# Empty neighbour slots read 128 spaced rows of zeros in place of one

## The chip, the core and the metric

One core of a Trainium2 chip runs the whole kernel. Its engines are TensorE (PE, matrix products and transposes; PEld is its weight load), VectorE (DVE), ScalarE (ACT), GpSimd (POOL, which also issues the indirect DMAs) and SyncE (SP, which issues the plain DMAs). Each runs its own instructions in order and waits for the others by semaphores. All DMAs run on the core's 16 DMA engines. The metric is the device time of one execution in microseconds (us).

## The reference

The input x is 8 graphs of 1024 nodes with 128 features; adj holds a sparse 0/1 adjacency matrix for each. Four layers follow, each added to x after a layer norm: a graph layer that takes the maximum over neighbours, a mixture of 8 experts (two of them for each node), masked attention with 8 heads, and a second mixture of 6 experts. The change is in the first layer alone:

```python
mask = A != 0
scores = jnp.where(mask, -jnp.arange(N), -inf)
vals, idx = jax.lax.top_k(scores, S)          # S = 25: the first 25 neighbours of each node
feats = X[idx], or -inf where the slot has no neighbour
agg = feats.max(over the slots)
agg = maximum(agg, 0) where degree <= S
out = relu(concat([X, agg]) @ W + b)
```

X is the layer norm of x. A node of degree below 25 has empty slots, and the maximum with 0 is then taken anyway. The graphs are drawn so that early nodes have many neighbours and late ones few: the fullest of the first 128 nodes has 61 to 68, of the last 128 none more than 8.

## The kernel before

The kernel works on graphs in a software pipeline. A pass carries four graphs at once, each in another stage: search and gather for the graph three ahead of the attention, the first mixture for the one two ahead, attention scores for the one ahead, and attention and the second mixture for the graph itself. The order of all steps is written out by hand in tables of step names (ORDERS), one table for each of the 12 passes (four that fill the pipeline, four alike, four that empty it), and every engine walks through the same list and does its part of each step. There is no planner.

A graph's nodes are 8 tiles of 128, one node per partition. The steps of the first layer for tile t are these:

- load_adj.t (SyncE, L749): 512 KB of adjacency into one of two places.
- deg.t and class.t (ScalarE, TensorE): counts neighbours and says whether the fullest row of the tile needs 8, 16 or 25 slots.
- find.t (VectorE, `find`): score = (adjacency not 0) * countdown, where countdown is 1024 minus the column; the eight largest scores are taken by max, more by match_replace and max; slot_idx = 1024 - score (L953), so that a neighbour n has index n, and an empty slot with score 0 has index 1024.
- gather.t (GpSimd, `search`): waits for the indices (L651), and from the third tile on for the maximum over the tile two before, whose half of the buffer G it fills. Then one indirect DMA for each slot (L818): 128 rows of 512 bytes, one for each partition, from the DRAM tensor `table` into G.
- pmax.t (VectorE, `pool_max`): waits for all gathers of the tile (L647), folds the slots by max (L973, L976), then with the floor, and tells GpSimd (L990) that the half of G is free.

`table` has 1025 rows: 1024 for the normed nodes, stored anew for each graph by store_x (SyncE, L739), which waits for the last maximum over the graph before, and one row of zeros, stored once at the start from a zeroed part of `tmp` (L689). VectorE has pmax in its row of work beside attention's row maxima (L1258), so a wait at L647 holds all that comes later there. GpSimd's other work is the scatter (L846) and collection (L862) of the first mixture's rows by indirect DMAs from and to `xs_dram` and `ys_dram`; it drains before a scatter and before a graph's first gather. SyncE's loads of weights, adjacency and masks run on the same 16 DMA engines.

Of the kernel before, what the change touches and what calls it, by code (L numbers as in the profile page):

```python
# [23 lines left out]
GRAPHS, NODES, C = 8, 1024, 128  # L24
P = 128
# [3 lines left out]
SLOTS = 25  # L29
TOP = 32  # L30
ROUNDS = TOP // 8
ROWS = NODES + 1
E0, HID0 = 8, 512
HC = HID0 // P
E1, RH = 6, 64
# [338 lines left out]
def graph_kernel(nc, x, adj, gW, gb, Wg, bg, W1, b1, W2, b2, Wq, Wk, Wv, Wo, bo,  # L374
                 rw1, rb1, rw2, rb2, ew1, eb1, ew2, eb2, ew3, eb3, out):
    ctx = ExitStack()
    with ctx:
        def sb(name, shape, dt=F32):
            return ctx.enter_context(nc.sbuf_tensor(name, shape, dt))

        def sem(name):
            return ctx.enter_context(nc.semaphore(name))

        table = nc.dram_tensor("table", (ROWS, C), F32, kind="Internal").ap()
        xs_dram = nc.dram_tensor("xs_dram", (SORTED, C), F32, kind="Internal").ap()
# [22 lines left out]
        countdown = sb("countdown", [P, NODES], F16)  # L408
# [24 lines left out]
        slot_idx = sb("slot_idx", [P, TILES, SLOTS], U32)  # L433
# [28 lines left out]
        WT = sb("WT", [2 * TILES * EP, P])  # L462
        tmp = sb("tmp", [P, HALF])
        bias_rows = tmp[:, 0:P]
        zrows = tmp[0:1, P:2 * P]
        HB = sb("HB", [P, 2, HC, HALF])

        adjm = sb("adjm", [P, NODES], I32)
# [43 lines left out]
        s_w = sem("weights_loaded")  # L512
        s_const = sem("constants_made")
        s_zero = sem("sorted_rows_zeroed")
        s_zrow = sem("zero_row_stored")
        s_ident = sem("identity_zeroed")
        s_made = sem("vector_constants_made")
        s_btp = sem("bias_transposed")
# [114 lines left out]
        def kept(b):  # L633

            return keeps[b % 3]
# [36 lines left out]
            late_loads.append((bias_diag[t * EP:t * EP + E0, t % HTILES, :], b2))  # L672
            late_loads.append((bias_diag[(TILES + t) * EP:(TILES + t) * EP + E1, t % HTILES, :], eb3))
        N_LOADS = 16 * (len(loads) + len(late_loads))
        N_CONST = 8

        @block.sync
        def _(sp):
            def body(ps, b, step):
                kind = step[0]  # L680
                if kind == "load_x":
# [3 lines left out]
                    if b == -4:  # L685
                        for t in range(2):
                            sp.dma_start(adjacency[t], adj_v[0, t, :, :]).then_inc(S[f"adj{int(t in ASIDE)}"], 16)
                        sp.wait_ge(s_const, N_CONST)
                        sp.dma_start(table[NODES:ROWS, :], zrows).then_inc(s_zrow, 16)  # L689
                elif kind == "again":  # L690
                    stored = at(ps, "tab")
                    if ps.near:
# [48 lines left out]
                elif kind == "load_adj":  # L741
                    t = step[1]
# [7 lines left out]
                elif kind == "load_mask":  # L750
                    t = step[1]
# [34 lines left out]
        def _(pool):  # L786
# [3 lines left out]
            pool.memset(before[:, :], 1.0).then_inc(s_ident, 1)  # L790
            pool.memset(tmp[:, 0:2 * P], 0.0).then_inc(s_const, 1)
            pool.memset(bias_diag[:, :, :], 0.0).then_inc(s_const, 1)
            pool.iota(countdown[:, :], pattern=[[-1, NODES]], base=NODES, channel_multiplier=0,
                      allow_small_or_imprecise_dtypes=True).then_inc(s_const, 1)
            pool.iota(eidx[:, :, :], pattern=[[0, TILES], [1, EP]], base=0, channel_multiplier=0,
                      allow_small_or_imprecise_dtypes=True).then_inc(s_const, 1)
            pool.iota(block_no[:, :], pattern=[[1, QUADS * HTILES]], base=0, channel_multiplier=0,
                      allow_small_or_imprecise_dtypes=True).then_inc(s_const, 1)
            pool.wait_ge(s_ident, 4)
            pool.affine_select(out=before[:, :], in_=before[:, :], compare_op=ALU.is_gt, fill=0.0,  # L800
                               base=0, pattern=[[1, P]], channel_multiplier=-1).then_inc(s_const, 1)
            for m in (ident, identb):
                pool.affine_select(out=m[:, :], in_=m[:, :], compare_op=ALU.not_equal, fill=1.0,
                                   base=0, pattern=[[-1, P]], channel_multiplier=1).then_inc(s_const, 1)
            pool.wait_ge(s_const, N_CONST)
            pool.wait_ge(s_zrow, 16)

            def search(ps, t):
# [7 lines left out]
                def fetch(s, times=1):  # L816
# [3 lines left out]
                        bass.IndirectOffsetOnAxis(slot_idx[:, t, s:s + 1], axis=0),  # L820
                        bounds_check=ROWS - 1, oob_is_err=False).then_inc(S[f"gat{t % 2}"], 16 * times)

# [60 lines left out]
        def _(dve):  # L883
# [48 lines left out]
            def find(ps, t, b):  # L932


                tp = top[:, t % 2, :]
                few, some = CLASS_SLOTS
                dve.wait_ge(*at(ps, "cat", ("class", t)))
                held_by(dve, dve_pad[:, 2:3])
                which = classes[b, t] = dve.value_load(degree_class[0:1, t:t + 1], min_val=0, max_val=2)
                dve.wait_ge(*at(ps, f"adj{int(t in ASIDE)}", ("load_adj", t)))  # L940
                dve.scalar_tensor_tensor(out=score[:, :], in0=adjacency[t], scalar=0,  # L941
                                         in1=countdown[:, :], op0=ALU.not_equal,
                                         op1=ALU.mult).then_inc(S["adjf"], 1)
                settle(dve.memset(tp[:, few:TOP], 0.0))
                settle(dve.max(tp[:, 0:few], score[:, :]))
                with dve.If(which > 0):
                    settle(dve.match_replace(score[:, :], tp[:, 0:few], score[:, :], 0.0))
                    settle(dve.max(tp[:, few:some], score[:, :]))
                    with dve.If(which > 1):
                        for r in range(some // 8, ROUNDS):  # L950
                            settle(dve.match_replace(score[:, :], tp[:, 8 * r - 8:8 * r], score[:, :], 0.0))
                            settle(dve.max(tp[:, 8 * r:8 * r + 8], score[:, :]))
                dve.tensor_scalar(slot_idx[:, t, :], tp[:, 0:SLOTS], -1.0, float(NODES),  # L953
                                  ALU.mult, ALU.add).then_inc(S["idx"], 1)

                dve.tensor_scalar(kept(b + 3)[:, t:t + 1], tp[:, 0:1], 0.0, None, ALU.is_gt)
                settle(dve.tensor_scalar(floor[:, t:t + 1], tp[:, SLOTS:SLOTS + 1], 0.0, LOWEST,
                                         ALU.is_gt, ALU.mult))
# [754 lines left out]
```

## Time and profile before

| what | value |
|---|---|
| median of 3 runs | 2785.38 us (2782.84 to 2788.39) |
| the profiled execution | 2763.13 us, span 2761.3 us |
| TensorE busy, mean granted clock | 2057.2 us (75%), 0.887 |
| VectorE busy | 1787.0 us (65%) |
| ScalarE busy | 1230.9 us (45%) |
| GpSimd busy | 1111.4 us (40%) |
| DMA | 277.10 MB, mean 100 GB/s |

The span is the time from the first to the last instruction of the profiled execution; its own time lies 1.8 us above. Busy shares are means over stages that differ: in the first 400 us the pipeline fills and TensorE is idle for most of the time, later it works for more than eight tenths. Rows of the trace give the start of an instruction in us from the span's start, its length, the engine, the line, the operation, what it writes and reads, and in brackets how long the engine stood idle before it and what released it. "issue" as a releaser means that the profile shows nothing that the engine waited for.

### The profile page before, as it was taken

Reading aid. Unit: us, or ns where it says so; the run is one execution under the profiler, and the core shown is the slowest. Engines: PE = TensorE matmul, PEld = TensorE weight load, DVE = VectorE, ACT = ScalarE, POOL = GpSimd, SP = SyncE. Lnnn points to the kernel's source line nnn. Section 1 sums busy time; section 2 is a strip of 40 time slices with the busy share of each in tenths; the row PEclk is TensorE's granted clock in tenths of the full one; section 3 lists DMA queues with packets and bytes.
Section 4 is the critical chain, followed back from the end, with each engine's and each line's share of the span. In section 5 each row is a group of like instructions: output and inputs, shape, how many; then the busy total and the mean of one; then the engine's idle time right before and its main releaser. Section 6 shows DMA issues by size and latency. Waiting matters only on the chain.

```text
span 2761.3 us, 45517 instructions
## 1 busy us (share of the span) xinstructions
PE 2057.2 (75%) x14226; PEld 1249.6 (45%) x14226; DVE 1787.0 (65%) x5212; ACT 1230.9 (45%) x2299; POOL 1111.4 (40%) x1207
## 2 busy tenths in 40 slices
PE   0013332687878898888888887888798989996898
PEld 0013331364546544664365544654465556441454
DVE  3455255787668866886688677885787367628614
ACT  1103211244744574546454664356355644651364
POOL 5757654754653266425552466146532200200000
PEclk9996765688889997999899997999899999996999
DMA  3766956772866267635673468527651243131000
GB/s 74 118 125 115 120 103 128 130 160 81 130 132 142 57 130 136 134 89 97 120 152 107 94 122 127 129 81 113 137 128 55 67 110 92 55 61 36 17 2 8
DMA packets 203352, 277.10 MB, mean 100 GB/s; under 512 B 30255, under 2 KB 126924, under 8 KB 203084
## 3 DMA queue, kind: packets, MB, share of 16 engines
q1 hardware_dynamic: 169548, 205.17, 26.1%
q0 software_dynamic: 33536, 68.75, 23.7%
q8 instruction: 120, 1.97, 0.3%
q14 instruction: 148, 1.21, 0.2%
HBM read 229.89 MB, written 43.52 MB: 99 GB/s over the span
## 4 chain that ended last, share of the span: by engine, by line
PE 35%; DVE 30%; issue 17%; POOL 7%; ACT 5%; DVEq 3%; DMA 3%; POOLq 1%; ACTq 0%; SPq 0%
DVE tmp L1258 14%; PE PY L1626 7%; PE PA L1612 7%; PE PA L1615 6%; POOL G L818 6%; PE PY L1684 2%; ACT HB L1414 2%; PE PA L1590 2%; PE PH L1676 2%; PE PY L1578 2%; PE PH L1568 2%; DVE G L973 2%; DMA parts<-in_adj 1%; DVE residual L1166 1%; DVE score L941 1%
## 5 line engine op out<-in xcount | busy, mean ns | idle before, releaser
L818 POOL DMA_INDIRECT G<-table,slot_idx x792 | 817.9, 1033 | 267.7 <-issue 265.3
L1414 ACT ACTIVATE HB<-PA 128x1024 f32<-128x1024 f32 x512 | 497.8, 1020 | 248.3 <-PE PA L1615 247.7
L1258 DVE CUSTOM_DVE_ANT_0 tmp<-PA,mask 128x1024 bf16<-128x1024 f32 x448 | 548.4, 1224 | 85.8 <-issue 85.8
L651 POOL TENSOR_TENSOR pool_pad<-pool_pad 1x1 f32<-1x1 f32 x143 | 31.3, 227 | 909.8 <-DVE dve_pad L990 351.1
L1612 PE MATMUL PA<-QS,KS 99*128 99x512 bf16 x896 | 355.5, 397 | 38.6 <-ACT HB L1414 22.5
L1590 PE MATMUL PA<-KS,QS 96*128 96x512 bf16 x896 | 287.9, 424 | 123.2 <-DVE MX L1258 115.8
L1615 PE MATMUL PA<-identb,mask 128*128 128x128 bf16 x3584 | 359.3, 224 | 0.0
L1615 PEld LDWEIGHTS PA<-identb,mask 128*128 128x128 bf16 x3584 | 286.8, 100 | 118.6 <-issue 16.5
L1394 ACT ACTIVATE home<-PH,mparts 128x128 f32<-128x128 f32 x736 | 209.1, 369 | 254.2 <-PE PH L1568 254.1
L1626 PE MATMUL PY<-HB,VS 128*32 128x512 f32 x2048 | 282.2, 626 | 0.5 <-ACT HB L1414 0.5
L1568 PE MATMUL PH<-XT,home 128*128 128x128 f32 x1472 | 223.8, 302 | 47.7 <-ACT XT L1387 25.3
L1568 PEld LDWEIGHTS PH<-XT,home 128*128 128x128 f32 x1472 | 205.2, 214 | 75.9 <-issue 37.7
L1437 ACT ACTIVATE parts<-PH,bias_T 128x512 f32<-128x512 f32 x192 | 131.7, 686 | 237.8 <-PE PH L1676 175.2
L647 DVE MEMSET dve_pad<- 1x1 f32 x668 | 39.3, 59 | 288.4 <-DMA G<-table,slot_idx 181.0
L1578 PE MATMUL PY<-W_sb,home 128*128 x1472 | 206.0, 286 | 10.7 <-ACT home L1394 8.7
L1578 PEld LDWEIGHTS PY<-W_sb,home 128*128 128x128 f32 x1472 | 196.0, 203 | 24.4 <-issue 16.7
L1590 PEld LDWEIGHTS PA<-KS,QS 96*128 96x128 bf16 x896 | 75.2, 103 | 276.7 <-DVE MX L1258 208.2
L1612 PEld LDWEIGHTS PA<-QS,KS 99*128 99x128 bf16 x896 | 89.0, 99 | 186.8 <-ACT HB L1414 140.5
L846 POOL DMA_INDIRECT xs_dram<-xn,dest x128 | 130.9, 1023 | 40.3 <-issue 40.3
L862 POOL DMA_INDIRECT G<-ys_dram,dest x128 | 127.8, 999 | 40.1 <-issue 40.1
L1684 PEld LDWEIGHTS PY<-ew_sb,parts 128*128 128x128 f32 x768 | 98.3, 196 | 84.2 <-ACT parts L1437 55.7
L1467 PE MATMUL PH<-excess,ones 128*1 128x2 f32 x128 | 12.2, 165 | 165.1 <-ACT excess L1333 158.8
(205 smaller groups left out, 2964.2 us busy)
## 6 DMA issues: line engine op xcount, KB each, us to landing
home<-in_L_ffn_W SPq DMA_DIRECT2D x184, 256.0 KB, 5.2
adjm<-in_adj SPq DMA_DIRECT2D x64, 512.0 KB
adj_sb<-in_adj SPq DMA_DIRECT2D x40, 512.0 KB
G<-table,slot_idx POOLq DMA_INDIRECT x792
parts<-in_adj SPq DMA_DIRECT2D x24, 512.0 KB, 6.7
home<-xs_dram SPq DMA_DIRECT2D x48, 256.0 KB, 6.0
ys_dram<-HB SPq DMA_DIRECT2D x48, 256.0 KB, 4.3
parts_dram<-parts SPq DMA_DIRECT2D x16, 768.0 KB
```

The costliest lines, as they stand in the source:

```text
L818: pool.indirect_dma_start(G[:, t % 2, s, :], None, table, bass.IndirectOffsetOnAxis(slot_idx[:, t, s:s + 1], axis=0), bounds_check=ROWS - ...
L1258: ins = dve.tensor_tensor_reduce(out=junk, in0=psum(ps, step)[:, :], in1=mask_of(b + 1)[:, t, :], scale=1.0, scalar=LOWEST, op0=ALU.add, o ...
L1394: ins = act.activation(hid[j % HIDDEN][:, c * P:(c + 1) * P], psum(ps, step)[:, c * P:(c + 1) * P], ACT.Gelu, bias=bias_of[:, k, n:n + 1])
L1414: act.activation(HB[:, kc % 2, 2 * pr:2 * pr + 2, :], psum(ps, key)[:, :].rearrange("p (h q) -> p h q", h=2), ACT.Exp, scale=float(D) ** - ...
L1437: act.activation(HE[:, k, :], psum(ps, step)[:, :], ACT.Relu, bias=bias_T[:, col + e:col + e + 1]).then_inc(*emptied(ps, step))
L1568: ins = pe.matmul(psum(ps, step)[:, c * P:(c + 1) * P], W1_home[:, j % HOMES, c * P:(c + 1) * P], rows, start=True, stop=True)
L1578: ins = pe.matmul(psum(ps, ("yb", q))[:, r * C:(r + 1) * C], hid[j % HIDDEN][:, c * P:(c + 1) * P], W2_sb[:, expert[j], c, :], start=(c == ...
L1590: ins = pe.matmul(psum(ps, step)[:, half[hf]], queries[0:SROWS, h, t * P:(t + 1) * P], keys[0:SROWS, h, half[hf]], start=True, stop=True)
L1612: pe.matmul(o, keys[0:SROWS + PARTS, h, kc * P:(kc + 1) * P], queries[0:SROWS + PARTS, h, half[qh]], start=True, stop=False)
L1615: ins = pe.matmul(o[:, qt * P:(qt + 1) * P], mask_of(b)[:, qh * HTILES + qt, kc * P:(kc + 1) * P], identb[:, :], start=False, stop=(qt == ...
L1626: ins = pe.matmul(psum(ps, key)[32 * hh:32 * hh + 32, :], VS[:, kc, (D + 1) * (g * GH + hh):(D + 1) * (g * GH + hh) + 32], HB[:, kc % 2, h ...
L1684: ins = pe.matmul(psum(ps, step)[:, tt * C:(tt + 1) * C], HE[:, 2, tt * P:(tt + 1) * P], ew_sb[:, 2, e, :], start=True, stop=True)
```

## The change

The table grows from 1025 to 2048 rows. All rows behind the nodes are zeros: 128 x 8 of them, written once at the start by one DMA of 512 KB from a zeroed tile, read with a step of 0 over the 8. An empty slot in partition p now has the index 1024 + 8p. For that, countdown becomes 1024 - column + 8p, whole numbers up to 2040, and the index is 1024 + 8p minus the score, from a column pad_row that one more iota makes. A neighbour's index is unchanged, and so are the maximum's operands, the number of gathers and their bytes. No instruction moves on any engine; GpSimd has one more.

```diff
-ROWS = NODES + 1
+APART = 8
+ROWS = NODES + P * APART
...
-        zrows = tmp[0:1, P:2 * P]
+        zrows = tmp[:, P:2 * P]
+        pad_row = sb("pad_row", [P, 1])
...
-        N_CONST = 8
+        N_CONST = 9
...
-                        sp.dma_start(table[NODES:ROWS, :], zrows).then_inc(s_zrow, 16)
+                        sp.dma_start(table[NODES:ROWS, :].rearrange("(p r) c -> p r c", r=APART),
+                                     zrows.unsqueeze(1).to_broadcast([P, APART, C])).then_inc(s_zrow, 16)
...
-            pool.iota(countdown[:, :], pattern=[[-1, NODES]], base=NODES, channel_multiplier=0,
+            pool.iota(countdown[:, :], pattern=[[-1, NODES]], base=NODES, channel_multiplier=APART,
+                      allow_small_or_imprecise_dtypes=True).then_inc(s_const, 1)
+            pool.iota(pad_row[:, :], pattern=[[0, 1]], base=NODES, channel_multiplier=APART,
                       allow_small_or_imprecise_dtypes=True).then_inc(s_const, 1)
...
-                dve.tensor_scalar(slot_idx[:, t, :], tp[:, 0:SLOTS], -1.0, float(NODES),
+                dve.tensor_scalar(slot_idx[:, t, :], tp[:, 0:SLOTS], -1.0, pad_row[:, 0:1],
                                   ALU.mult, ALU.add).then_inc(S["idx"], 1)
```

## Rows read from the trace of the kernel before

**Rows 1.** Page, chain that ended last: shares of the span by engine.

```profile
PE 35%; DVE 30%; issue 17%; POOL 7%; ACT 5%; DVEq 3%; DMA 3%; POOLq 1%; ACTq 0%; SPq 0%
```

**Rows 2.** Page, costliest groups: xcount | busy us, mean ns | idle before, releaser.

```profile
L818 POOL DMA_INDIRECT G<-table,slot_idx x792 | 817.9, 1033 | 267.7 <-issue 265.3
...
L647 DVE MEMSET dve_pad<- 1x1 f32 x668 | 39.3, 59 | 288.4 <-DMA G<-table,slot_idx 181.0
```

**Rows 3.** Page, DMA queues: packets, MB, share of 16 engines.

```profile
q0 software_dynamic: 33536, 68.75, 23.7%
```

**Rows 4.** Busy us by engine, TensorE's clock, DMA share, GB/s, three stretches.

```profile
52.00:61.00 9.00, 0.00 (x0) 0.00 (x0) 0.00 (x0) 0.00 (x0) 7.00 (x9) 1.00 0.72 47
...
212.00:220.00 8.00, 0.69 (x11) 0.50 (x11) 5.96 (x29) 2.18 (x8) 5.07 (x6) 0.50 0.95 47
...
2349.00:2370.00 21.00, 17.56 (x82) 9.98 (x81) 16.67 (x52) 7.26 (x12) 15.98 (x16) 1.00 0.19 50
```

**Rows 5.** Tile G: landing of the 128 gathers from ys_dram.

```profile
DMA to landing us min/median/max: 2.5/2.6/5.7
```

**Rows 6.** Timeline, GpSimd: start us, length us, instruction [idle before it, releaser].

```profile
26.04 0.18 POOL L651 TENSOR_TENSOR pool_pad<-pool_pad 1x1 f32<-1x1 f32 x1 [21.89 <-DVE slot_idx L953]
...
97.28 0.18 POOL L651 TENSOR_TENSOR pool_pad<-pool_pad 1x1 f32<-1x1 f32 x1 [2.07 <-DVE dve_pad L990]
...
310.46 1.00 POOL L818 DMA_INDIRECT G<-table,slot_idx  x1 [0.31 <-issue]
...
334.30 0.18 POOL L651 TENSOR_TENSOR pool_pad<-pool_pad 1x1 f32<-1x1 f32 x1 [12.02 <-DVE dve_pad L990]
...
368.37 1.00 POOL L818 DMA_INDIRECT G<-table,slot_idx  x1 [0.30 <-issue]
...
377.52 0.47 POOL L651 TENSOR_TENSOR pool_pad<-pool_pad 1x1 f32<-1x1 f32 x3 [8.15 <-DVE dve_pad L990]
...
441.46 1.00 POOL L818 DMA_INDIRECT G<-table,slot_idx  x1 [0.30 <-issue]
```

**Rows 7.** Timeline, VectorE: the instruction behind five waits for a gather.

```profile
176.12 0.06 DVE L647 MEMSET dve_pad<- 1x1 f32 x1 [3.32 <-DMA G<-table,slot_idx]
...
330.66 0.06 DVE L647 MEMSET dve_pad<- 1x1 f32 x1 [21.93 <-DMA G<-table,slot_idx]
...
375.38 0.06 DVE L647 MEMSET dve_pad<- 1x1 f32 x1 [9.70 <-DMA G<-table,slot_idx]
...
453.04 0.06 DVE L647 MEMSET dve_pad<- 1x1 f32 x1 [17.01 <-DMA G<-table,slot_idx]
...
1062.56 0.06 DVE L647 MEMSET dve_pad<- 1x1 f32 x1 [6.66 <-DMA G<-table,slot_idx]
```

**Rows 8.** Timeline, SyncE's queue: a weight load, and the table's store.

```profile
141.24 13.72 SPq L724 DMA_DIRECT2D Wat_sb<-in_L_gnn_Wq  x1
...
180.86 0.40 SPq L739 DMA_DIRECT2D table<-XT  x1
```

**Rows 9.** Timeline, TensorE: five instructions that it stood idle before.

```profile
778.08 0.39 PE L1612 MATMUL PA<-QS,KS 99*128 99x512 bf16 x1 [2.83 <-DVE MX L1258]
...
827.60 1.73 PE L1669 MATMUL PH<-XB,ew_sb 128*128 128x512 f32 x2 [2.68 <-DVE lg L1016]
...
1067.58 0.61 PE L1612 MATMUL PA<-QS,KS 99*128 99x512 bf16 x1 [4.07 <-DVE MX L1258]
...
1700.93 2.08 PE L1669 MATMUL PH<-XB,ew_sb 128*128 128x512 f32 x2 [5.72 <-DVE lg L1016]
...
1739.44 2.05 PE L1568 MATMUL PH<-XT,home 128*128 128x128 f32 x8 [3.98 <-DMA home<-in_L_ffn_W]
```

**Rows 10.** DMA issues: KB each, median us from issue to landing.

```profile
table<-XT SPq DMA_DIRECT2D x8, 512.0 KB, 3.5
```

**Rows 11.** Groups by form, VectorE: two tensor_scalar lines.

```profile
L953 DVE TENSOR_SCALAR slot_idx<-top 128x25 uint32<-128x25 f32 x64 | 13.3, 207 | 18.7 <-issue 18.1
...
L923 DVE TENSOR_SCALAR xn<-residual,mv,rstd 128x128 f32<-128x128 f32 x192 | 51.5, 350 | 2.3 <-issue 0.4
```

## What the change was predicted to do

> **What bounds the kernel now.** I read the chain of waits first, by engine [rows 1]. TensorE has 35%, VectorE 30%, GpSimd 7%; "issue" has 17%. That last share is the one to open up: it is time that the chain can give to no engine. The costliest group of the page [rows 2] is GpSimd's indirect gather, 792 of them at 1033 ns, and the group of L647, VectorE's first instruction behind a wait, has stood idle 288.4 us, 181.0 of them for "DMA G<-table,slot_idx". So VectorE waits for gathers that GpSimd has already issued. The kernel's own order says what stands behind such a wait: VectorE is in order, so everything it has left; GpSimd, which may not refill a buffer of G before the maximum over it is done; and TensorE and ScalarE through them.
>
> Is it the gather's issue or its transfer that is slow? The queue of software DMAs takes 23.7% of all 16 engines for 68.75 MB [rows 3]. Three stretches in which nearly nothing else moves answer it [rows 4]. From 2349 to 2370 us, 16 gathers of other kind (rows of ys_dram, nearly all different) move 50 GB/s with the DMA engines busy 0.19 of the time. From 52 to 61 us the last slots of a tile of 25 move 47 GB/s and keep them busy 0.72; from 212 to 220 us the same slots of the next graph, at 0.95. The same bytes, the same number of descriptors, five times the engine time. What differs is where the rows lie. From the drawn graph (the neighbours of each node, cut at the tile's 8, 16 or 25 slots) 69,288 of the 101,376 rows fetched are the row of zeros, 68%. Slots are filled in order, so the zeros crowd into a tile's last slots: 370 of the 792 gathers fetch it for 112 partitions or more, 130 for all 128. A real neighbour is fetched at most 29 times in one gather, in the median gather once. So one row of 512 bytes gives about 47 GB/s and no more, at DMA engines that are all but full. At that rate a gather of 65,536 bytes takes 1.39 us. GpSimd's own pace is the 50 GB/s of the spread rows, one in 1.31 us, so the zeros fall behind, more so when other loads share the engines, and the last slots land late.
>
> How late: a gather of spread rows lands 2.6 us after its instruction starts (median, minimum 2.5) [rows 5]. The last gathers of tiles start at 310.46, 368.37 and 441.46 us [rows 6]; VectorE's waits for them end at 330.66, 375.38 and 453.04 [rows 7]: 20.2, 7.0 and 11.6 us.
>
> **The change, part by part.** The instructions and their order stay, but for one iota. An empty slot of partition p now fetches row 1024 + 8p, 128 different rows, 4 KB apart.
>
> *Gathers.* I take it that an all-zero gather then costs what rows 4 show for spread rows, 0.19 of the engines at 50 GB/s: 68.75 MB at 50 GB/s are 1375 us, times 0.19 are 261 us, 9.5% of the span where rows 3 have 23.7%. Nothing in the trace reads 512-byte rows exactly 4 KB apart, so the bounds are these 0.19 and the 0.95 of today. I take the near end, since there the rows differ as they will now. Landing falls to 2.6 us. What that is worth is read stage by stage.
>
> A, up to 186 us, the first graph: GpSimd issues without a break but for waits such as the 2.07 us at 97.28 [rows 6], and VectorE waits 3.32 us at 176.12 for the last tile [rows 7]: 5.4 us. The shorter waits of that kind I have not listed, and estimate at half as much again: 8. Against it: the next graph's gather waits for the store of the table, which SyncE issues at 180.86, straight behind the weight loads, one of which held the queue for 13.72 us from 141.24 on [rows 8]. If that queue is as slow as before, A gives nothing; if it drains faster because the DMA engines are freer, up to 11. Bounds 0 to 11, value 8.
>
> B, 186 to 398 us, the second graph, GpSimd's path still: the wait of 12.02 us that ends at 334.30 [rows 6] was for the maximum at 330.66; landed at 310.46 + 2.6 = 313.1, that is done before GpSimd asks, and all 12.0 go. The 8.15 us at 377.52 shrink by 7.0 - 2.6 = 4.4. Together 16. Bounds 12 (the second absorbed by other VectorE work) and 20 (small waits added).
>
> C, 398 to 453 us: 11.6 - 2.6 = 9.0 of the 17.01 us that VectorE waits [rows 7]; TensorE has nothing else then. Bounds 6 to 9, value 9.
>
> From 453 to 700 us one short wait: nothing.
>
> E, the passes after 700 us. Here the chain misleads. VectorE's 6.66 us at 1062.56 [rows 7] stand in it in full, but TensorE works through them: what it loses is the 4.07 us of idle that end at 1067.58 [rows 9], when its queue runs dry. I go by TensorE's idle time: 2.83 and 2.68 in the pass at 700, 4.07 in the next and as much in its twin after that, 5.72 and 3.98 in the one after (the last is a wait for a weight load beside a tile's gathers) [rows 9]. Sum 23.4, value 23. Bounds 10, if its other waits grow by half of it, and 38, the same scaled by 6.66/4.07.
>
> F, the clock: the same 512-column matmul takes 0.39 us after the 2.83 us of idle and 0.61 after the 4.07 [rows 9], that is, TensorE is granted the lower of its two levels (1.2 instead of 2.4 GHz) for some time behind the longer wait. Shorter waits keep some of it: 0 to 9, value 5.
>
> G, other loads on the same DMA engines: DMA is 3% of the chain [rows 1], some 80 us, mostly adjacency tiles and weights loaded beside a gather. As TensorE covers most of that too, a tenth: 8. Bounds 0 and 25.
>
> *What is added.* One iota of 128 numbers on GpSimd, which then stands idle 21.89 us until 26.04 [rows 6]: covered. The one store of zeros grows from 0.5 to 512 KB, once, behind loads that were issued before it; a store of 512 KB to this table lands in 3.5 us [rows 10], and the first reader is the gather behind 26.04: covered, at most 3 without that cover. The index computation takes its start from a column instead of a constant: 64 instructions of 207 ns for 25 columns, and a like one with two such columns does 128 columns in 350 ns [rows 11]. No surcharge shows; 0, at most 64 x 0.05 = 3.
>
> Sum: 8 + 16 + 9 + 23 + 5 + 8 = 69 us; by the near ends 28, by the far ends 112. The profiled execution took 2763.13 us (span 2761.3) and would take 2694. The runs have their median at 2785.38, 22 us above it; I take the same difference off: **2716 us**.
>
> **The rivals.** *TensorE absorbs more* (chance 0.12): the landing waits go, but B's second wait, A and most of E reappear as waits for other things, since the order is fixed: 2785 - 28 = 2757. For it: TensorE's idle time in the passes is small already. Against: up to 453 us it hardly works.
>
> *More than that* (0.08): what the DMA engines gain goes to the loads in full: 2785 - 112 = 2673.
>
> *Still one crowded place* (0.08): the 128 rows are different but land on as little of the memory as the one row did. Then each gather stays at 47 GB/s, every wait stays, and the time is 2785, within 6 us. In favour: 4 KB is a power of two, and the trace has no access just like it. Against: the spread rows of [rows 4] show that the limit belongs to the place and not to the descriptors. The Trainium skill has a rule that speaks against this change, in DMA: Bandwidth & Descriptors, section "Latency and other measured facts": rows at a large power-of-two pitch slow HBM copies, half rate at 4 MiB, put down, unverified, to channels that coincide. By that rule a power-of-two pitch would be suspect; yet its own figure at 512 KiB is nearly the full rate and 4 KiB of added pitch restored it, so it bears against the rival at this distance; no run here shows it so far.
>
> *Worse than one row* (0.05), the side of slower: one repeated row may be served from something that holds it, and 128 rows each opened anew may be slower. It decides as soon as an all-zero gather takes more than the 1.39 us of now. At twice that, each of the 370 crowded gathers gains 1.4 us; two of eight graphs lie on GpSimd's path, some 92 gathers, 129 us, about half hidden until the buffer comes round, and TensorE's 23 us of idle double: 2785 + 65 + 23 = 2873.
>
> **How the numbers follow.** My forecast has 0.67 and a range of its own of 2673 to 2757. A measurement of this kernel can tell 0.2%, 5.6 us, from no change. Faster: 0.67 + 0.12 + 0.08 = 0.87; the same 0.08; slower 0.05. The range runs from 2673 to 2765: past 2757, as the absorbing case has a spread of its own, and without the last two cases, 0.13.
>
> **What would show it.** The software queue near 10% of the engines with the same 68.75 MB; a stretch of last slots at 47 to 50 GB/s with a share near 0.2; no VectorE wait for G behind the second graph's fourth tile, and L647's 181.0 us down to about 90 (the part of a wait in which GpSimd still issues stays); GpSimd's wait of 12.02 us gone; TensorE's idle behind the tile of the pass at 1062 us below 1.5 us. Wrong it would be if the share stays at 0.7 or more (still crowded), or if the share falls and the time moves by under 28 us (absorbed), or if the passes after 700 us shorten by over 10 us each (more than TensorE's idle).

## The result, and the profile after

| | before | after |
|---|---|---|
| median of the runs compared | 2786.61 us (2782.84 to 2788.39, 4 runs) | 2682.94 us (2677.18 to 2689.91, 4 runs) |
| ratio | | 0.9637, 95% interval 0.9619 to 0.9656 |
| profiled execution | 2763.13 us | 2677.18 us |
| its span | 2761.3 us | 2675.4 us |

The change makes the kernel 3.6% faster, 103.7 us by the medians and 86 us by the two profiled executions. The profiled execution of before is not among its four timed runs and lies 20 us below the fastest of them; on another chip the same two kernels gave a ratio of 0.9726 (e9). 2716 was predicted, range 2673 to 2765: the time is inside, 33 us below the point. Two executions beside e5 to e8 at a granted clock of 0.72 (before 3021.67 us, e7 3010.88 us) are left out of every median. In the page of the changed kernel, first the software queue, which answers to [rows 3] (packets, MB, share of 16 engines):

```profile
q0 software_dynamic: 33536, 68.75, 9.6%
```

The same packets and bytes take 9.6% of the engines instead of 23.7%; 9.5% was predicted. The chain by engine, which answers to [rows 1], and the two groups of [rows 2], whose lines are now L823 and L649:

```profile
PE 36%; DVE 32%; issue 14%; POOL 8%; ACT 5%; DVEq 3%; POOLq 1%; ACTq 0%; DMA 0%
...
L823 POOL DMA_INDIRECT G<-table,slot_idx x792 | 820.2, 1036 | 263.1 <-issue 259.9
...
L649 DVE MEMSET dve_pad<- 1x1 f32 x668 | 39.2, 59 | 221.1 <-DMA G<-table,slot_idx 134.5
```

"DMA" goes from 3% of the chain to 0%, "issue" from 17 to 14%. GpSimd's gathers cost what they cost before (1036 ns against 1033). VectorE still stands 134.5 us behind gathers, where about 90 was predicted: 114.2 of it lie in the first two graphs (131.0 before) and 17.6 in the wait of step C; in the passes after 700 us these waits fall from 31.4 to 2.6 us. The three stretches of [rows 4], at the same slots (us by engine, TensorE's clock, DMA share, GB/s):

```profile
52.00:61.00 9.00, 0.00 (x0) 0.00 (x0) 0.00 (x0) 0.00 (x0) 7.00 (x9) 1.00 0.18 51
194.00:202.00 8.00, 1.78 (x17) 1.50 (x16) 5.18 (x44) 2.18 (x8) 5.69 (x6) 0.50 0.17 51
2263.50:2284.50 21.00, 17.41 (x82) 9.98 (x81) 16.57 (x51) 7.26 (x12) 15.97 (x16) 1.00 0.20 50
```

The last slots of a tile, 0.72 and 0.95 before, now look like gathers of spread rows: 0.18 and 0.17, at 51 GB/s, which is GpSimd's own pace.

**Where the time came from.** SyncE's stores mark the stages (table<-XT ends the search of a graph, out_x a whole pass). Start of the same store in the two profiles:

| store | before, us | after, us | gained so far |
|---|---|---|---|
| table, 2nd graph | 180.86 | 163.05 | 17.8 |
| table, 3rd | 382.86 | 350.15 | 32.7 |
| table, 4th | 641.13 | 601.39 | 39.7 |
| out_x, 1st | 937.98 | 895.15 | 42.8 |
| out_x, 2nd | 1227.17 | 1175.64 | 51.5 |
| out_x, 3rd | 1517.26 | 1455.17 | 62.1 |
| out_x, 4th | 1817.98 | 1741.99 | 76.0 |
| out_x, 5th | 2113.74 | 2028.05 | 85.7 |
| out_x, 8th | 2757.67 | 2671.71 | 86.0 |

One profile is one execution, and TensorE's clock differs from one to the next. With the experiments there are three profiles with all empty slots on one row (before, e1, e12) and seven with them spread (after, e2, e3, e4, e9, e10, e11). The same stages, as means over the three and the seven (us; idle is the stage without TensorE's busy time):

| stage, from store to store | one row | spread | shorter by | of it TensorE busy | of it idle |
|---|---|---|---|---|---|
| to table, 2nd | 180.6 | 165.1 | 15.5 | -0.5 | 16.0 |
| to table, 3rd | 202.8 | 187.7 | 15.1 | 5.1 | 10.0 |
| to table, 4th | 260.1 | 250.1 | 10.0 | 1.2 | 8.8 |
| to out_x, 1st | 296.2 | 295.4 | 0.7 | 0.0 | 0.8 |
| to out_x, 2nd | 289.9 | 282.3 | 7.6 | 5.8 | 1.8 |
| to out_x, 3rd | 288.8 | 281.3 | 7.5 | 4.4 | 3.1 |
| to out_x, 4th | 299.1 | 287.7 | 11.4 | 4.1 | 7.3 |
| to out_x, 5th | 294.8 | 287.0 | 7.7 | 2.4 | 5.3 |
| to out_x, 8th | 644.4 | 642.9 | 1.5 | 1.8 | -0.3 |

The number of matmuls per pass is the same (1778 or 1779), so a shorter busy time is a higher clock. Sum 77 us: 41 before the first pass that stores a graph, 34 in the four passes after it, half of those in the clock. The two views of the pair, before and then after, for the second and third out_x:

```profile
937.98:1227.17 289.19, 252.99 (x1778) 154.10 (x1778) 220.15 (x645) 154.69 (x290) 136.84 (x147) 0.92 0.56 117
1227.17:1517.26 290.09, 253.31 (x1778) 153.58 (x1778) 219.57 (x645) 154.66 (x290) 135.48 (x147) 0.92 0.58 117
```

```profile
895.15:1175.64 280.49, 244.81 (x1778) 149.62 (x1778) 220.38 (x645) 154.35 (x289) 136.21 (x147) 0.96 0.45 121
1175.64:1455.17 279.53, 245.15 (x1778) 149.96 (x1778) 220.41 (x645) 154.30 (x289) 137.02 (x147) 0.96 0.45 121
```

Busy time falls by 8.2 us a pass at a clock of 0.96 instead of 0.92; the rest of the stretch is 36.2 and 36.8 before, 35.7 and 34.4 after.

### The profile page after: what moved, and what is told of

Read it like the earlier page. It is cut to its first block, busy times and chain, and to the rows that moved or that the text cites. A ratio compares the mean times of both kernels' runs of the same rounds, so it can differ in the third digit from the quotient of the medians.

```text
span 2675.4 us, 45518 instructions
## 1 busy us (share of the span) xinstructions
PE 2020.6 (76%) x14226; PEld 1225.8 (46%) x14226; DVE 1789.7 (67%) x5212; ACT 1229.7 (46%) x2299; POOL 1115.2 (42%) x1208
## 4 chain that ended last, share of the span: by engine, by line
PE 36%; DVE 32%; issue 14%; POOL 8%; ACT 5%; DVEq 3%; POOLq 1%; ACTq 0%; DMA 0%
DVE tmp L1263 16%; PE PA L1617 7%; PE PY L1631 7%; PE PA L1620 6%; POOL G L823 6%; ACT HB L1419 3%; PE PY L1689 3%; PE PA L1595 2%; DVE G L978 2%; PE PH L1681 2%; PE PY L1583 2%; PE PH L1573 1%; DVE residual L1171 1%; DVE mask L1257 1%; DVE st L904 1%
## 5 line engine op out<-in xcount | busy, mean ns | idle before, releaser
L823 POOL DMA_INDIRECT G<-table,slot_idx x792 | 820.2, 1036 | 263.1 <-issue 259.9
L1595 PE MATMUL PA<-KS,QS 96*128 96x512 bf16 x896 | 281.3, 415 | 125.3 <-DVE MX L1263 119.6
L1617 PE MATMUL PA<-QS,KS 99*128 99x512 bf16 x896 | 352.9, 394 | 30.1 <-ACT HB L1419 19.5
L1573 PE MATMUL PH<-XT,home 128*128 128x128 f32 x1472 | 215.4, 295 | 12.6 <-ACT XT L1392 3.6
L1573 PEld LDWEIGHTS PH<-XT,home 128*128 128x128 f32 x1472 | 197.2, 207 | 40.1 <-issue 23.0
L1583 PEld LDWEIGHTS PY<-W_sb,home 128*128 128x128 f32 x1472 | 190.3, 198 | 16.6 <-issue 8.6
L649 DVE MEMSET dve_pad<- 1x1 f32 x668 | 39.2, 59 | 221.1 <-DMA G<-table,slot_idx 134.5
L851 POOL DMA_INDIRECT xs_dram<-xn,dest x128 | 131.2, 1025 | 40.7 <-issue 40.7
L1171 DVE SCALAR_TENSOR_TENSOR residual<-PY,wts,residual 128x128 f32<-128x128 f32 x384 | 108.1, 344 | 35.7 <-PE PY L1689 29.4
```

The lines of the kernel that those rows point to most:

```text
L823: pool.indirect_dma_start(G[:, t % 2, s, :], None, table, bass.IndirectOffsetOnAxis(slot_idx[:, t, s:s + 1], axis=0), bounds_check=ROWS - ...
L1171: ins = dve.scalar_tensor_tensor(out=res_f[:, t, :], in0=psum(ps, key)[:, tt * C:(tt + 1) * C], scalar=wts[1][:, TILES + t, e:e + 1], in1= ...
L1573: ins = pe.matmul(psum(ps, step)[:, c * P:(c + 1) * P], W1_home[:, j % HOMES, c * P:(c + 1) * P], rows, start=True, stop=True)
L1583: ins = pe.matmul(psum(ps, ("yb", q))[:, r * C:(r + 1) * C], hid[j % HIDDEN][:, c * P:(c + 1) * P], W2_sb[:, expert[j], c, :], start=(c == ...
L1595: ins = pe.matmul(psum(ps, step)[:, half[hf]], queries[0:SROWS, h, t * P:(t + 1) * P], keys[0:SROWS, h, half[hf]], start=True, stop=True)
L1617: pe.matmul(o, keys[0:SROWS + PARTS, h, kc * P:(kc + 1) * P], queries[0:SROWS + PARTS, h, half[qh]], start=True, stop=False)
```

## The experiments

All kernels are the changed one with a small edit. Theory 1 of the first ones: one row of HBM is the bottleneck, so any spreading cures it. Each is timed beside the kernel before on its own chip, which took 2762.15 us for e1 to e4, 2765.94 for e5 to e8 and 2759.31 for e9 to e12.

**e1: one row again, in the larger table.** The table keeps 2048 rows; all empty slots point to row 1024.

```diff
-pool.iota(countdown[:, :], pattern=[[-1, NODES]], base=NODES, channel_multiplier=APART,
+pool.iota(countdown[:, :], pattern=[[-1, NODES]], base=NODES, channel_multiplier=0,
-pool.iota(pad_row[:, :], pattern=[[0, 1]], base=NODES, channel_multiplier=APART,
+pool.iota(pad_row[:, :], pattern=[[0, 1]], base=NODES, channel_multiplier=0,
```

> The changed kernel with its table of 2048 rows, its store of 512 KB and its index arithmetic, but every empty slot again on row 1024. Theory 1 (one row gives about 47 GB/s, and that is all): 2787 us, within 6 us of the kernel before, ratio 0.998 to 1.002, software queue at 23 to 24% of the engines. Rival (what helped is that the larger table moves the other DRAM tensors): 2683 us, ratio 0.96, and 9.6%.

2763.33 us, ratio to before 0.9996 (0.9985 to 1.0008); the queue is back:

```profile
q0 software_dynamic: 33536, 68.75, 23.5%
```

So the extra iota, the larger table, the 512 KB of zeros and the start from a column cost nothing that can be measured, and the whole gain lies in which rows are read.

**e2: 128 rows side by side** (channel_multiplier=1 in both iotas). **e3 and e4: four rows**, one for each 32 partitions, side by side or 8 apart (the iota of countdown gets channel_multiplier=0, that of pad_row goes):

```diff
+for k in range(4):
+    settle(dve.memset(pad_row[32 * k:32 * k + 32, :], float(1 * k)))   # e4: 8 * k
+settle(dve.tensor_scalar(countdown[:, :], countdown[:, :], pad_row[:, 0:1], None, ALU.add))
+settle(dve.tensor_scalar(pad_row[:, :], pad_row[:, :], float(NODES), None, ALU.add))
```

> Empty slots on 128 rows side by side (1024 + p), 64 KB in all. Theory 1 (the limit belongs to a row): as the changed kernel, 2683 us, ratio 0.963, software queue near 9.6%. Rival (the limit belongs to a place larger than a row, some KB, and the distance is what helps): between the two, about 2730 us, ratio 0.98, with the queue at 13 to 20%.

> Empty slots on four rows side by side, one for each 32 partitions (1024 to 1027, 2 KB in all). Theory 1: four rows give 4 x 47 = 188 GB/s, more than the 50 GB/s at which GpSimd asks, so the time is within 10 us of the changed kernel, ratio 0.963 to 0.968, queue 10 to 13%. Rival (a place larger than 2 KB): as before, ratio near 1.00, queue 23%.

> Empty slots on four rows, 8 rows (4 KB) apart, one for each 32 partitions. Theory 1 and the rival of a larger place both: within 10 us of the changed kernel, ratio 0.963 to 0.968. It tells against both if it is slower than 0.975 (then four rows are too few). Beside the four adjacent rows it gives the worth of the distance alone.

| | median us | ratio to before, interval | software queue |
|---|---|---|---|
| e2, 128 adjacent | 2680.2 | 0.970 (0.9663 to 0.9737) | 9.2% |
| e3, 4 adjacent | 2688.18 | 0.9722 (0.9706 to 0.9738) | 9.2% |
| e4, 4 rows 8 apart | 2683.85 | 0.9718 (0.9702 to 0.9734) | 10.6% |
| e11, 2 adjacent | 2683.27 | 0.9717 (0.9699 to 0.9736) | 10.8% |

All intervals overlap: in the time, neither the distance nor the number of rows can be told apart from two rows on. The queue takes 9.1 to 9.6% in the profiles with 128 rows and 9.2 to 10.8% with four or two. The ratios expected of e3 and e4, 0.963 to 0.968, were counted from 2787 us for before; by their times both are within the 10 us of the changed kernel that were expected.

**e11: two rows** (range(2) and 64 partitions each in the edit above).

> Two adjacent rows of zeros, one for 64 partitions each. One row gave 43 to 47 GB/s, GpSimd issues at 50. Theory 1 (each row serves its own 43 to 47 GB/s, so two serve 90): two rows are enough, software queue below 14%, time within 12 us of four rows (2684 to 2696). Theory 2 (the rows share one place because they are adjacent): four adjacent ones were enough, so a place would have to be smaller than 1 KB; then two adjacent rows stay near one row: queue above 20%, time above 2740.

```profile
q0 software_dynamic: 33536, 68.75, 10.8%
```

Two adjacent rows, 1 KB together, are enough. So a crowded place of 1 KB or more is out, unless an edge of one falls just between these two rows.

**e12: one row, but the last of the table** (base=ROWS - 1, channel_multiplier=0 in both iotas).

> All empty slots on one row again, but on the last of the table (row 2047, 512 KB farther) in place of row 1024. Theory 1: it is any single row, wherever it lies: same as before, ratio 0.997 to 1.003, queue 23 to 24%. Theory 2: the place of row 1024 (right behind the nodes' rows, which other loads read and write) was the cause: the ratio falls below 0.99.

2757.99 us, ratio 0.9997 (0.9984 to 1.0011), queue 23.6%. It isn't the place of row 1024: the two single rows tried, the first and the last of the zeros, do the same.

**e5: the price alone.** Seven plain loads of 512 KB from the zeros into G, one after the other, ahead of the first gather: all 1024 rows; then each partition's row 8 times, the rows 8, 4, 2 and 1 apart; then one row for all 1024 reads, twice.

```diff
...   # probes: the seven sources; GpSimd waits for all seven loads
+for n, src in enumerate(probes):
+    sp.dma_start(G[:, 0, 0:APART, :], src).then_inc(s_probe, 16)
+    sp.wait_ge(s_probe, 16 * (n + 1))
```

> The changed kernel with seven plain loads of 512 KB put ahead of its first gather, one after the other, each 128 partitions x 8 rows of 512 bytes from the rows of zeros: all 1024 rows; then each partition's own row eight times over, the rows 8, 4, 2 and 1 apart; then row 1024 for all, twice. The total time is of no use here (some 60 us longer). Theory 1: the last two take about 11 us each (524,288 bytes at 47 GB/s) and all others 4 to 6 us. Rival (a larger place): 1 apart and 2 apart take clearly longer than 8 apart, 7 us or more.

The DMA issues in the windows of the fifth load (rows 1 apart) and of the two from one row: KB each, median us from issue to landing.

```profile
G<-table SPq DMA_DIRECT2D x1, 512.0 KB, 3.5
...
G<-table SPq DMA_DIRECT2D x1, 512.0 KB, 14.4
...
G<-table SPq DMA_DIRECT2D x1, 512.0 KB, 14.4
```

And two stretches of the trace, the DMA share and GB/s at the end of each: while the load of rows 1 apart runs, and while one of one row does.

```profile
26.50:29.50 3.00, 0.00 (x0) 0.00 (x0) 2.49 (x3) 0.00 (x0) 0.00 (x0) 1.00 0.58 175
...
45.00:57.00 12.00, 0.00 (x0) 0.00 (x0) 0.00 (x0) 0.00 (x0) 0.00 (x0) 1.00 0.15 40
```

1024 reads of one row land after 14.4 us (some 11 were expected), the same bytes from different rows after 3.5 to 4.8 us (4 to 6). 512 KB in 14.4 us are 36 GB/s with the wait at both ends, 40 in the middle of the load. So one row is slow without GpSimd, without indirect addresses and without other traffic. What differs from the gathers is the engines' share: 0.15 here, 0.72 to 0.95 in [rows 4]. Share times 16 engines times the stretch, divided by the rows of 512 bytes moved, gives the engine time of one row: 27 ns in the load of rows 1 apart, 31 ns in that of one row, 29 ns in the changed kernel's gathers (52 to 61 us), but 126 ns in the same gathers of before. In the plain load the engines are thus not busier, they stand idle between reads; in the gathers they count as busy. That both meet the same limit is likely by the rates (36 to 40 and 47 GB/s) but not shown, and why one row can't be read faster no run shows.

**e6 and e7: where the gain lies.** Spread rows in the first two graphs only, and in the last six only; countdown shifts by 8p between them (a second column of pad_row holds 8p, from one more iota), and the index computation takes pad_row or the constant.

```diff
+spread = b + 3 < 2          # e7: b + 3 >= 2
+if spread != now[0]:
+    settle(dve.tensor_scalar(countdown[:, :], countdown[:, :], pad_row[:, 1:2], None,
+                             ALU.add if spread else ALU.subtract))
+    now[0] = spread
...
+dve.tensor_scalar(slot_idx[:, t, :], tp[:, 0:SLOTS], -1.0, pad_row[:, 0:1] if spread else float(NODES),
```

> Empty slots spread only for graphs 0 and 1, on one row for graphs 2 to 7 (VectorE shifts the countdown by 8p once in between, under 2 us). From the two profiles, where the changed kernel is 32.7 us ahead when the second graph's table is stored: gain about 33 us in the profile, 35 to 42 us in the runs, ratio 0.985 to 0.988. If what the first stage gains is given back later: ratio above 0.993.

> Empty slots on one row for graphs 0 and 1, spread for graphs 2 to 7. If the gains of the stages add up: the rest, about 53 us in the profile and up to 65 us in the runs, ratio 0.976 to 0.981; of that, 8 to 10 us in each of the two passes between the stores of graphs 0, 1 and 2, with TensorE's idle time unchanged and its clock at 0.96 instead of 0.92.

e6: 2730.19 us, ratio 0.9876 (0.9841 to 0.991). e7: 2715.68 us, ratio 0.981 (0.9778 to 0.9842). 1.24% and 1.9% add up to 3.1%; the whole change gave 2.7% in e9 and 3.0% in e2, on other chips. So the gains are made where the gathers are, and no large part of them is given back later. The marks agree: in e6 the table store of the third graph starts at 352.72 us, 30.1 before its place in before, and that of the fourth at 615.44, only 25.7 before (this stage takes 258.0 to 264.0 us in the three profiles with one row, 262.7 in e6); in e7 the third is at 384.74, nothing gained, and the gain at the fifth out_x is 34.9 us. What e6 keeps is A and B; what e7 keeps is made mostly in passes in which TensorE works 85% of the time. The detail expected of e7, 8 to 10 us in each of the passes to the second and third out_x at a clock of 0.96, came true in one of them: 9.7 us at 0.96, but 5.3 at 0.93 in the other.

**e8: one tile on one row.** Only tile 2 of graphs 4 and 5 (spread = not (t == 2 and b + 3 in (4, 5)) in the edit above).

> The changed kernel, but tile 2 of graphs 4 and 5 goes back to one row (VectorE shifts the countdown there and back, under 3 us in a pass). Step E of the prediction (only TensorE's idle time counts): each of the two passes loses 3 to 5 us. Theory 2 (the wait costs a stretch at the lower clock beside it): each loses 8 to 10 us, TensorE's busy time in the pass grows by some 6 us and its clock falls from 0.96 to 0.93 or less.

2696.1 us, ratio 0.9743 (0.9717 to 0.9768). In the trace, the two passes between out_x stores that hold those gathers, and the two behind them:

```profile
896.49:1183.81 287.32, 248.97 (x1778) 152.10 (x1778) 221.24 (x647) 154.44 (x289) 137.65 (x147) 0.93 0.46 118
1183.81:1473.39 289.58, 251.64 (x1778) 152.72 (x1778) 221.92 (x647) 154.62 (x289) 136.94 (x147) 0.92 0.45 117
1473.39:1759.51 286.12, 249.99 (x1778) 152.73 (x1778) 224.46 (x649) 154.93 (x290) 145.59 (x155) 0.93 0.44 120
1759.51:2045.85 286.34, 243.91 (x1779) 151.24 (x1779) 217.43 (x627) 152.39 (x284) 136.01 (x147) 0.95 0.42 113
```

The first two are 5.0 and 8.3 us longer than the means of the spread kernels (282.3, 281.3), the last two 1.6 and 0.7 shorter (287.7, 287.0). Of the 5.0, 3.6 is TensorE's idle and 1.4 its busy time; of the 8.3, 3.8 and 4.5. The first is near step E's 3 to 5, the second in Theory 2's 8 to 10. How one such wait goes through, VectorE and then TensorE in the timeline, and in before [rows 7, 9]:

```profile
1021.18 0.06 DVE L649 MEMSET dve_pad<- 1x1 f32 x1 [6.59 <-DMA G<-table,slot_idx]
```

```profile
1026.19 0.61 PE L1625 MATMUL PA<-QS,KS 99*128 99x512 bf16 x1 [5.93 <-DVE MX L1271]
```

```profile
1011.30:1021.30 10.00, 8.96 (x83) 4.19 (x81) 2.90 (x7) 5.82 (x6) 1.88 (x2) 1.00 0.94 142
1021.30:1031.30 10.00, 4.61 (x24) 2.55 (x24) 6.18 (x13) 2.50 (x3) 5.82 (x7) 0.66 0.11 34
1031.30:1041.30 10.00, 6.11 (x31) 1.59 (x30) 8.06 (x20) 1.06 (x4) 7.72 (x8) 0.78 0.31 99
1041.30:1051.30 10.00, 8.28 (x25) 3.91 (x24) 8.81 (x18) 1.05 (x4) 7.83 (x10) 0.50 0.61 171
1051.30:1061.30 10.00, 8.52 (x43) 6.69 (x42) 7.15 (x27) 5.66 (x12) 8.00 (x10) 0.70 1.08 159
```

The same place in the changed kernel, where no tile is late:

```profile
1010.00:1020.00 10.00, 9.10 (x84) 4.25 (x83) 6.87 (x17) 5.82 (x6) 3.80 (x5) 1.00 0.32 109
1020.00:1030.00 10.00, 6.38 (x49) 2.66 (x48) 7.06 (x15) 3.56 (x6) 7.75 (x8) 1.00 0.33 105
1030.00:1040.00 10.00, 7.01 (x18) 1.92 (x19) 8.88 (x20) 0.46 (x3) 7.69 (x11) 0.60 0.30 99
1040.00:1050.00 10.00, 8.33 (x47) 6.69 (x46) 8.16 (x30) 5.47 (x12) 7.99 (x10) 0.72 1.04 176
1050.00:1060.00 10.00, 8.56 (x59) 6.54 (x58) 8.68 (x23) 7.01 (x17) 7.74 (x8) 1.00 1.07 217
```

One late tile alone brings back before's picture: DMA engines at 0.94, VectorE 6.59 us behind the gather (6.66 in before), TensorE's queue dry for 5.93, then four stretches of 10 us at a granted clock of 0.66, 0.78, 0.50 and 0.70. A clock of 0.50 is the lower of the two levels, 1.2 GHz, so that is 27 us at it in all (twice what is missing to 1, times 10, summed: 6.8 + 4.4 + 10 + 6). Without the late tile the clock falls too, but later and for half as long, 1.00, 0.60, 0.72 and 1.00: 14 us. Other profiles show how far such a number carries. The same four stretches, placed by the out_x store, in both passes: 14 to 21 us at the lower level in the seven spread kernels (mean 15.6), 20 to 31 in before, e1, e12 and e6, where this tile reads one row (mean 24.3), 27 and 34 in e8. So late gathers go with some 9 us more at the lower level here, by estimate (half of them) worth 4 to 5 us of TensorE's time in such a pass. The idle part is of the size that the prediction gave such a tile (3 to 5). The clock part shows in these means; one profile can't give its size, since the spread kernels' own busy times for these two passes run from 244.8 to 250.4 us.

**e9 and e10: why the wait at 453 us did not shrink.** e9 is the changed kernel once more. e10 lets SyncE issue the 24 loads of QS and KS of the first scores only when the maximum over the late tile is done.

```diff
                     sp.wait_ge(*stored)
+                    if b == -1:
+                        sp.wait_ge(*at(ps, "aggr", ("pmax", 0)))
```

> The changed kernel itself, beside the kernel before, on the chip of the next three runs. In the first comparison the kernel before took 2786.61 us and the profiled executions of before and after 2763.13 and 2677.18; on two other chips the kernel before took 2762.15 and 2767.47. Theory 1: the 22 us by which the first runs of before stood above its profiled execution are not an offset of every kernel but belong to the one crowded row on that chip; the changed kernel takes 2677 to 2690 here too, and the ratio is 0.970 where before takes 2765, 0.964 where it takes 2785. Theory 2, the prediction's step: a fixed 22 us between runs and profile; then the changed kernel takes some 2700 wherever before takes 2785, and 2680 elsewhere.

> The changed kernel with one wait added: in the first pass that stores scores, SyncE issues the 24 loads of QS and KS (128 KB each, 3.1 MB) only when VectorE has taken the maximum over the tile whose gathers end at 410 us. In the changed kernel these gathers land 9.9 us after the last of them, with the DMA engines at 0.81 to 1.09. Theory 1: the loads of QS and KS on the same engines make the gather late, and step C (9 us) failed for that; VectorE's wait of 17.64 us that ends at 419.95 shrinks by 6 to 8 us to some 10, and as TensorE needs QS only at 429.5 and has idle time there, the out_x store at 895 us comes 3 to 8 us earlier. The time falls by 3 to 8 us, some 2677. Theory 2: the landing is late for another reason (the number of descriptors still queued on the software queue); the wait stays at 17.6, and the loads now come 8 to 15 us later, so that the time grows by up to 10 us. Theory 3: the wait shrinks, but TensorE's first scores wait for QS as long; time within 2 us of the changed kernel.

e9: 2689.07 us (2674.44 to 2692.93), ratio 0.9726 (0.97 to 0.9751). e10: 2677.37 (2672.16 to 2683.04), 0.9697 (0.9677 to 0.9716), the lowest median of all. e9 does not part its two theories: where before takes 2759 us, both expect some 2680 to 2690. First e9: the wait on VectorE, and the stretches from the last gather on.

```profile
422.73 0.06 DVE L649 MEMSET dve_pad<- 1x1 f32 x1 [16.51 <-DMA G<-table,slot_idx]
```

```profile
407.00:412.00 5.00, 4.27 (x21) 3.90 (x19) 0.00 (x0) 2.93 (x6) 3.84 (x4) 0.50 1.07 179
412.00:420.00 8.00, 0.54 (x3) 0.44 (x3) 0.00 (x0) 0.00 (x0) 0.14 (x1) 0.50 1.08 144
```

Then e10: the same wait, the same stretches, the delayed loads on SyncE's queue, and TensorE's wait for them.

```profile
413.76 0.06 DVE L649 MEMSET dve_pad<- 1x1 f32 x1 [9.42 <-DMA G<-table,slot_idx]
```

```profile
407.00:412.00 5.00, 3.56 (x16) 3.49 (x16) 0.00 (x0) 1.62 (x4) 3.91 (x4) 0.50 0.19 54
412.00:420.00 8.00, 0.00 (x0) 0.00 (x0) 4.81 (x13) 0.00 (x0) 0.08 (x1) 0.50 0.03 9
```

```profile
419.41 2.68 SPq L774 DMA_DIRECT2D QS<-parts_dram  x6
```

```profile
433.71 1.89 PE L1597 MATMUL PA<-KS,QS 96*128 96x512 bf16 x4 [10.31 <-DMA KS<-parts_dram]
```

Without the QS and KS loads the engines stand at 0.19 instead of 1.07 around the last gather (which ends at 412.1 in both) and at 0.03 instead of 1.08 behind it, and it lands 1.7 us after it instead of 10.6. The wait falls by 7.1 us. TensorE now waits 10.31 us for KS, and its first scores come at 433.71 us instead of 432.30, but the rest of the stage starts earlier: from the store at 352.82 to that at 603.63 the stage takes 250.8 us in e9, and 245.5 in e10 (351.77 to 597.25). 5.3 us of it arrive, inside the 3 to 8 of Theory 1, and outside what the other six spread profiles show for this stage (249.9 to 251.5). The sign that was named for it, an out_x store 3 to 8 us earlier than at 895, is blurred by the next pass, which takes 291.5 to 297.3 us in the spread kernels: 894.04 in e10, 900.63 in e9. In the time the five runs each don't settle it: the means are 2685.9 and 2677.6, 8.4 us apart, with an interval of about 10 either way.

## Why the prediction was right, and where not

**Gathers: right.** The near end was taken (0.19 of the engines, 50 GB/s), and the rows after say 0.17 to 0.18 at 51. The queue at 9.6% was predicted at 9.5. The rival of the crowded place falls by e2, e3 and e11: even neighbours in 1 KB serve the full pace, and 4 KB apart is no slower than side by side (e4 beside e3, e2 beside the changed kernel). The Trainium skill's rule on large power-of-two pitches (DMA: Bandwidth & Descriptors, section "Latency and other measured facts") names pitches from 512 KiB up, which no run here tries; at 4 KB no loss shows in the time. "Worse than one row" falls with the result.

**A, first graph: 8 predicted, bounds 0 to 11; 17.8 in the pair, 15.5 in the means.** Mis-sized, past its own far end. In after, SyncE's store, GpSimd's first gather of the next graph and VectorE's last wait of the first:

```profile
163.05 0.41 SPq L742 DMA_DIRECT2D table<-XT  x1
```

```profile
167.33 0.18 POOL L653 TENSOR_TENSOR pool_pad<-pool_pad 1x1 f32<-1x1 f32 x1 [8.18 <-DMA table<-XT]
```

```profile
160.97 0.06 DVE L649 MEMSET dve_pad<- 1x1 f32 x1 [1.19 <-DMA G<-table,slot_idx]
```

The same wait of GpSimd in before, a row that the prediction didn't read:

```profile
184.63 0.18 POOL L651 TENSOR_TENSOR pool_pad<-pool_pad 1x1 f32<-1x1 f32 x1 [16.81 <-DMA table<-XT]
```

The last gather of the first graph ends 16.81 us before the first of these instructions starts in before (167.82) and 8.18 us before it in after (159.15): the gathers themselves got 8.7 us shorter, where one wait of 2.07 was listed, and the way from the last of them to the start of the table's store 9.1 (from 13.0 to 3.9). The step that failed is the estimate of "half as much again" on two listed waits. Of the 9.1, 6.5 is landing: 176.12 - 167.82 = 8.3 us in before, 160.97 - 159.15 = 1.8 in after. The prediction took VectorE's 3.32 us of standing for that, which is only the end of the lateness, since VectorE itself came late from the tiles before. The rest, 2.7, is SyncE's queue behind the weight loads, the "up to 11" of the prediction; it now runs dry at 142.5 us and the store waits for the maximum alone.

**B, second graph: 16 predicted, 14.9 in the pair, 15.1 in the means.** Right, by its own steps: GpSimd's 12.02 us are gone, and the 8.15 at 377.52 shrank by 4.4, to the digit:

```profile
344.81 0.47 POOL L653 TENSOR_TENSOR pool_pad<-pool_pad 1x1 f32<-1x1 f32 x3 [3.77 <-DVE dve_pad L995]
```

**C, the wait at 453 us: 9 predicted, nothing gained.** In after it is as long as the 17.01 us before. The wait in after, the two stretches from its last gather on, and the second of them in before:

```profile
419.95 0.06 DVE L649 MEMSET dve_pad<- 1x1 f32 x1 [17.64 <-DMA G<-table,slot_idx]
```

```profile
407.00:412.00 5.00, 1.62 (x8) 1.53 (x8) 0.00 (x0) 0.28 (x1) 2.43 (x3) 0.50 1.09 150
412.00:420.00 8.00, 0.00 (x0) 0.00 (x0) 0.05 (x1) 0.00 (x0) 0.00 (x0) 0.50 1.08 166
```

```profile
445.00:453.00 8.00, 0.00 (x0) 0.00 (x0) 0.00 (x0) 1.38 (x4) 0.00 (x0) 0.50 0.83 167
```

The step that failed took the whole 11.6 us of landing for the zeros' doing and put 2.6 in its place. The stretch moves 150 to 166 GB/s, three times a gather's pace, and moved 167 in before: other loads had the engines, which the prediction could have read. e10 shows that they are those of QS and KS. With these issued later, the landing falls by the 8.9 us that C counted on, VectorE's wait by 7.1, and 5.3 of it reach the end of the stage. "Nothing" for 453 to 700 us was wrong the other way: by the maxima of the tiles 4.8 us of this stage's gain come at tile 2 of that graph, where no long wait stood, so that the stage has 7.0 in the pair all the same (10.0 in the means, e10 among them).

**E, TensorE's idle in the passes: 23 predicted, bounds 10 to 38; 18.3 in the means** (0.8, 1.8, 3.1, 7.3, 5.3). Right in size, not place by place: the 5.5 us of the pass at 700 did not come back (0.8), the tile at 1062 us and its twin gave 1.8 and 3.1 instead of 4.07 each, the pass after 7.3 instead of 9.7, and the fifth, for which nothing was listed, gave 5.3. TensorE's idle of 4.07 us ahead of that tile's matmul is absent from the changed kernel, as foreseen; in the pair its idle elsewhere in the pass grew in return. From the pair alone one would say that E failed (36.2 and 36.8 us outside TensorE's work against 35.7 and 34.4). The means correct that.

**F, the clock: 5 predicted, bounds 0 to 9; 16.7 in the means of the four passes.** The step that failed is the size of what follows a wait. It was read off two matmuls (0.39 and 0.61 us [rows 9]) and not summed over the stretch behind them: behind the tile of e8 that stretch holds 24.3 us at the lower level in the mean of the profiles in which it is late and 15.6 where it is not. **G, other loads: 8 predicted.** It has no part of its own in the stages. The loads did get faster: from issue to landing an adjacency tile into `parts` takes 3.7 us instead of 6.7, a weight load into `home` 3.7 instead of 5.2 (medians of the two pages). What that gives is not separated from the idle of A to E.

**The offset.** The sum was made against the profiled execution: 2694 predicted, 2677 measured, so the terms gave 17 too little in this pair; by the means of the stages, 77 us, it is 8. Then 22 us were added, the difference between runs and profile of before, as if it belonged to every kernel. The changed kernel's runs lie at 2682.94, 6 above its profile. On the experiments' three chips the kernel before took 2759 to 2766, as its profile, and the spread kernels 2677 to 2690 everywhere. So the 22 us belonged to the kernel before in that one comparison; it is this comparison, not e9, that speaks against a fixed offset. Which part of it was slower there, no run shows; it stays open. The miss of 33 us is these two: 17 in the terms, 16 in the offset.

**What would have made it wrong.** "Passes shorter by over 10 us each" happened in part: 8.7, 10.6, 13.9 and 9.7 us in the pair, one of four over 10 in the means, and the prediction's own reading of that sign, more than TensorE's idle, was the right one: it is the clock. The rival "TensorE absorbs more" (2757) is far off; "more than that" (2673) is near by accident, since the far ends came in A and F and not in the loads. Of the signs of being right, two failed: the 90 us of waits, and "no VectorE wait for G behind the second graph's fourth tile". There VectorE still waits 5.77, 4.26, 9.74 and 7.55 us for the next four tiles, mostly while GpSimd issues their gathers, and then the 17.64 of C.

## What to carry to other kernels

Where a gather pads its lists, let the padding point to two or more different rows, not to one; in gathers the share of the DMA queue beside its GB/s shows the crowding (0.72 to 0.95 at 47 GB/s against 0.19 at 50), in a plain load it does not (0.15). Before a late landing is put down to one cause, look at the bytes moved in that stretch: at three times the gather's pace the lateness belongs to whatever else was issued, and another order of those loads can be the cure. And count a wait that empties TensorE's queue with the slower clock behind it, over tens of us, from several profiles.

## What the runs showed that was not expected

- One 512-byte row read by 1024 descriptors gives 36 to 40 GB/s from a plain load as well, but with the DMA engines at only 0.15; through the software queue the same crowding shows as 0.72 to 0.95. Two adjacent rows cure the gathers (10.8% of the queue against 9.2% for 128).
- The profiles of the same program differ in TensorE's busy time for one pass by 5.4 us (244.81 in after, 250.18 in e9) at granted clocks of 0.96 and 0.93: as much as the change moves it. Only the means over three and seven profiles separate the two.
